# Loads and gathers of the expert stage moved into the end of the attention stage, its table built between its first products, and empty rows of far blocks skipped

## The chip, the core and the metric

The kernel runs on one core of a Trainium2 chip, as one launch. Its engines run their own instruction streams and meet at semaphores: TensorE (PE, with its weight loads as PEld), VectorE (DVE), ScalarE (ACT), GpSimd (POOL) and SyncE (SP), which only issues DMAs here. GpSimd issues the indirect DMAs (gathers, scatters, adds). The metric is device time in microseconds, the median of the timed runs; lower is better. Matrix products run in fp32r, each fp32 operand split into a high part (ScalarE copies it to fp32r) and a low part (VectorE subtracts), so a product of two fp32 matrices is three matmuls.

## What is computed

One layer over x (16 batches of 128 tokens, width 512) and a context of 2048 rows per batch: x plus cross-attention, x plus self-attention (16 heads), and x plus a mixture of 32 experts with a shared expert. What the change touches is the last part:

```
scores = softmax(xf @ Wg); weights, indices = top_k(scores, 4)
for e in range(32):
    pos = nonzero(pair_expert == e, size=1024, fill_value=P)
    xg  = xf[tok]                                   # the expert's tokens
    out = (silu(xg @ W1[e]) * (xg @ W3[e])) @ W2[e] * w[:, None]
    y   = y.at[tok].add(out)
z = (silu(xf @ Ws1) * (xf @ Ws3)) @ Ws2
return y + z
```

xf is the normalised x, 2048 tokens, and each of the 8192 (token, expert) pairs goes to one expert.

## The kernel before

Three stages follow one another, each a block of its own; at the end of a block every engine executes a DRAIN and all meet before the next block begins.

**Stage one**, `cross_attention` (L86), is not touched.

**Stage two**, `self_attention_and_routing` (L806), works on four groups of four batches (`step(g, more)` on each engine). In a group TensorE projects keys, values and queries, scores and mixes, then does the shared expert (`shared_up`, `shared_down`, L1605 and L1617) while VectorE routes: `choose` (L1341) takes the four best experts and the counts so far, a matmul on TensorE (`rank_pairs`, L1598) gives each pair its rank within its expert, and `place` (L1368) turns ranks into slots. VectorE's order in a group is `shared_inner(0)`, `hidden_low(0)`, `choose`, `shared_inner(1)`, `hidden_low(1)`, `place` (L1463 to 1471). Then GpSimd scatters the (token, weight) pairs into the DRAM table `pair_of_slot`, 16 indirect DMAs of 128 pairs (L1087), and waits for them. Per expert the first 256 slots are "kept" (two blocks of 128 rows, always computed), the rest is "far". The tables are filled beforehand with empty entries whose weight is 0 and whose token is one of 256 dummy rows behind the real ones (L1046, L1047), so an empty row is gathered and added like any other. SP stores the normalised rows (`normed_rows`) and the running result (`out`).

**Stage three**, `experts` (L1716), runs over 64 kept blocks (two for each expert, `kept_turn`) and then over as many far blocks as are needed, rounded up to pairs (`turns_of_table`, L1796). Its head: SP loads `near_pair` (the tokens and weights of the kept blocks), two constants and the weights of four experts (1.5 MB each, ring `w_raw` of RING = 4); GpSimd makes some constants and issues six gathers (AHEAD = 6) into the ring `xg` of eight; TensorE and VectorE build a small table that says which far blocks exist (L2022 to 2049 and L2161 to 2167, fifteen steps counted by `table_steps`); SP, having waited for the table, fetches the pairs of seven far blocks (L1828) and then refills weights as slots come free. A block j is: `turn_x` (transpose of the gathered rows, PE L2132), `x_high` and `x_low`, `go_up` (12 matmuls), `gate_of` and `inner`, `turn_h`, `h_high` and `h_low`, `go_down` (6 matmuls), `y_out` (ACT L1957, times the pair weight), and the add of y to the tokens' rows of `out` by an indirect DMA with accumulation (POOL L1872). The stages of neighbouring blocks overlap: at step j TensorE does `turn_x(j+3)`, `go_up(j+2)`, `turn_h(j+1)`, `go_down(j)`.

For far blocks the order of queues matters. GpSimd's step n issues `gather_far(n + 6)`, which waits for that block's pairs, and then `add_far(n)`, which waits for y and for every earlier add. SP's step n loads the weights of block n + 4, waits until the adds before block n have landed, and fetches the pairs of block n + 7. ScalarE's order in a step is `x_high(j+3)`, `w2_high` of the next block, `w13_high` of block n + 3, `gate_of(j+2)`, `h_high(j+1)`, `y_out(j)`.

## Time and profile before

| | us |
|---|---|
| median of 3 timed runs | 1646.14 (1645.64 to 1650.95) |
| profiled execution, device time | 1655.06 |
| its span, first to last instruction | 1652.9 |
| stage two from / stage three from | 672.0 / 1165.98 |
| busy in the span: PE, DVE, ACT, POOL | 1482.7, 1092.6, 919.2, 474.8 |
| share of the span: PE, DVE, ACT, POOL | 90%, 66%, 56%, 29% |

The page cuts the span into 40 slices and gives the busy tenths of each engine in it:

```profile
PE   3899999999999999499999999998399999998674
POOL 0111111112122110200220400403266666676442
PEclk9899999999999999699999999999599999999877
DMA  7767676666666663522021111110678999999776
```

A digit is a tenth of a slice of 41.3 us. PE is at 9 nearly everywhere; slices 17 (stage one to two), 28 and 29 (two to three) and the last four stand out. PEclk is the granted TensorE clock, in tenths. The DMA line is low through stage two and high in stage three, where each expert's weights are streamed.

### The profile page before, as it was taken

To read this page: it belongs to the slowest core of one execution; us is meant where nothing else is said; L and a number is where in the kernel's file an instruction comes from. 1 tells how busy PE (TensorE), PEld (TensorE's weight loads), DVE (VectorE), ACT (ScalarE), POOL (GpSimd) and SP (SyncE) were. 2 spreads that over 40 slices of the span, in tenths; PEclk is the share of its full clock that TensorE was granted. 3 is DMA by queue.
4 is the path that set the end of the run, shared out by engine and by line. 5 is a ranking of instruction groups with operands and counts; after the bars stand their busy time and mean duration, and the time that the engine had idled before them with its cause. 6 is when DMAs were issued, how large, how long until landed. Compare 5 with 4: busy or idle time off the path is not lost. (4 is left out here: it accounts for less than half of the span.)

```text
span 1652.9 us, 25718 instructions
## 1 busy us (share of the span) xinstructions
PE 1482.7 (90%) x7276; PEld 1203.7 (73%) x7276; DVE 1092.6 (66%) x1679; ACT 919.2 (56%) x1590; POOL 474.8 (29%) x400
## 2 busy tenths in 40 slices
PE   3899999999999999499999999998399999998674
PEld 2677777778778777378888888886287887877553
DVE  5788887887888885546546456264376777766654
ACT  5677677767777774244253262261265666666543
POOL 0111111112122110200220400403266666676442
PEclk9899999999999999699999999999599999999877
DMA  7767676666666663522021111110678999999776
GB/s 243 248 234 229 229 227 227 230 225 231 218 216 228 228 229 121 193 67 65 29 54 44 51 38 38 52 46 33 247 216 240 268 264 264 261 254 256 252 219 199
DMA packets 101759, 298.13 MB, mean 180 GB/s; under 512 B 16882, under 2 KB 34291, under 8 KB 94547
## 3 DMA queue, kind: packets, MB, share of 16 engines
q1 hardware_dynamic: 81714, 255.06, 45.4%
q0 software_dynamic: 20000, 42.55, 12.1%
q8 instruction: 19, 0.31, 0.1%
q14 instruction: 26, 0.20, 0.0%
HBM read 254.77 MB, written 34.41 MB: 175 GB/s over the span
## 5 line engine op out<-in xcount | busy, mean ns | idle before, releaser
L506 DVE TENSOR_TENSOR xa_ctx_lo<-xa_raw,xa_ctx_hi 128x1024 fp32r<-128x1024 f32 x256 | 338.3, 1347 | 58.6 <-ACT xa_ctx_hi L358 57.9
L358 ACT ACTIVATE xa_ctx_hi<-xa_raw 128x1024 fp32r<-128x1024 f32 x256 | 266.0, 1060 | 135.3 <-DMA xa_raw<-ctx_cols 60.6
L2052 DVE TENSOR_TENSOR ex_w_lo<-ex_w_raw,ex_w_hi 128x1024 fp32r<-128x1024 f32 (+1 forms) x96 | 169.6, 1769 | 77.9 <-ACT ex_w_hi L1923 76.4
L81 PE MATMUL ex_up<-ex_w_hi,ex_xT_hi 128*128 128x512 f32 x320 | 140.9, 440 | 31.0 <-DVE ex_w_lo L2052 28.5
L1872 POOL DMA_INDIRECT out<-ex_y,ex_near_pair x64 | 133.0, 2078 | 117.2 <-ACT ex_y L1957 66.0
L1923 ACT ACTIVATE ex_w_hi<-ex_w_raw 128x1024 fp32r<-128x1024 f32 (+1 forms) x96 | 143.2, 1496 | 35.6 <-DMA ex_w_raw<-W_expert 35.6
L308 POOL TENSOR_TENSOR xa_var_eps<-xa_mean_var,xa_eps_pow 128x1 f32<-128x1 f32 x16 | 3.0, 190 | 468.6 <-DVE xa_mean_var L525 468.6
L82 PE MATMUL ex_up<-ex_w_lo,ex_xT_hi 128*128 128x512 f32 x320 | 133.0, 416 | 0.0
L83 PE MATMUL ex_up<-ex_w_hi,ex_xT_lo 128*128 128x512 f32 x320 | 132.4, 414 | 0.0
L81 PE MATMUL xa_scores<-xa_ctx_hi,xa_cw_hi 128*128 128x512 f32 x256 | 102.6, 401 | 6.7 <-DVE xa_cw_lo L506 6.7
L81 PE MATMUL xa_summed<-xa_ctx_hi,xa_probsT_hi 128*128 128x512 f32 x256 | 106.8, 417 | 0.3
L83 PE MATMUL xa_summed<-xa_ctx_hi,xa_probsT_lo 128*128 128x512 f32 x256 | 100.8, 394 | 0.0
L82 PE MATMUL xa_scores<-xa_ctx_lo,xa_cw_hi 128*128 128x512 f32 x256 | 100.7, 394 | 0.0
L82 PE MATMUL xa_summed<-xa_ctx_lo,xa_probsT_hi 128*128 128x512 f32 x256 | 100.6, 393 | 0.0
L83 PE MATMUL xa_scores<-xa_ctx_hi,xa_cw_lo 128*128 128x512 f32 x256 | 100.5, 392 | 0.0
L81 PEld LDWEIGHTS ex_up<-ex_w_hi,ex_xT_hi 128*128 128x128 f32 x320 | 64.6, 202 | 46.0 <-issue 33.9
L2052 DVE TENSOR_TENSOR ex_xT_lo<-ex_turn,ex_xT_hi 128x512 fp32r<-128x512 f32 x81 | 55.6, 686 | 61.1 <-ACT ex_xT_hi L1923 61.0
L1140 ACT ACTIVATE sa_probs<-sa_scores,sa_neg_max 128x128 f32<-128x128 f32 x256 | 72.5, 387 | 23.5 <-DVE sa_neg_max L1286 23.3
L1869 POOL DMA_INDIRECT ex_xg<-normed_rows,ex_near_pair x64 | 75.0, 1171 | 21.6 <-issue 19.2
L1957 ACT ACTIVATE ex_y<-ex_down,ex_near_pair 128x512 f32<-128x512 f32 x64 | 44.0, 688 | 63.8 <-PE ex_down L83 62.7
L83 PEld LDWEIGHTS ex_up<-ex_w_hi,ex_xT_lo 128*128 128x128 f32 x320 | 64.3, 201 | 16.2
L1923 ACT ACTIVATE ex_xT_hi<-ex_turn 128x512 fp32r<-128x512 f32 x81 | 47.9, 592 | 50.2 <-PE ex_turn L2132 49.5
(303 smaller groups left out, 3797.0 us busy)
## 6 DMA issues: line engine op xcount, KB each, us to landing
ex_w_raw<-W_expert SPq DMA_DIRECT2D x50, 1536.0 KB, 8.6
xa_raw<-ctx_cols SPq DMA_DIRECT2D x128, 512.0 KB, 4.7
xa_raw<-ctx_rows SPq DMA_DIRECT2D x128, 512.0 KB, 4.5
out<-sa_acc SPq DMA_DIRECT2D x18, 256.0 KB, 2.0
xa_x_in<-x SPq DMA_DIRECT2D x16, 256.0 KB, 5.3
xa_raw<-W_lT SPq DMA_DIRECT2D x8, 512.0 KB, 4.3
x_rows<-xa_x SPq DMA_DIRECT2D x16, 256.0 KB, 5.2
normed_rows<-sa_xn_second SPq DMA_DIRECT2D x16, 256.0 KB, 2.0
```

What stands on the lines that cost most here:

```text
L81: nc.tensor.matmul(out, sh, mh, start=first, stop=False)
L82: nc.tensor.matmul(out, sh, ml, start=False, stop=False)
L83: return nc.tensor.matmul(out, sl, mh, start=False, stop=last)
L308: nc.gpsimd.tensor_tensor(var_eps[:], mean_var[:, 1:2], eps_pow[:, 0:1], ALU.add).then_inc(rstd_steps.sem, 1)
L358: return nc.scalar.activation(out, src, ACT.Copy)
L506: return V.tensor_tensor(out, raw, hi.bitcast(F32), ALU.subtract)
L1140: last = nc.scalar.activation(probs[:, h, :], S[:, c, r * P:(r + 1) * P], ACT.Exp, bias=neg_max[:, h:h + 1])
L1869: pool.indirect_dma_start(xg[:, u, :], None, normed, bass.IndirectOffsetOnAxis(ap=pairs, axis=0)).then_inc(gathered[u], 16)
L1872: pool.indirect_dma_start(out, bass.IndirectOffsetOnAxis(ap=pairs, axis=0), y[:, u, :], None, compute_op=ALU.add).then_inc(added, 16)
L1923: return nc.scalar.activation(out, src, ACT.Copy)
L1957: nc.scalar.activation(y[:, u, :], down[u % 2][:], ACT.Copy, scale=weight).then_inc(y_done.sem, 1)
L2052: return V.tensor_tensor(out, raw, hi.bitcast(F32), ALU.subtract)
```

## The change

- **Shared room.** Constants (`ident`, `before`), `near_pair`, the weight ring and the gather ring become shared between stages two and three. The weight ring lies over stage two's `wqk` and `wv`, the gather ring over its `probs` and `probsT`.
- **Last group of stage two.** After the normalised rows are stored, SP loads the weights of experts 0 to 3 once the last projections are done. After the scatters have landed it loads `near_pair`, and GpSimd issues two gathers (EARLY = 2) before the block ends. VectorE runs `choose` before `hidden_low(0)` and `place` before `shared_inner(1)`, and TensorE does the rank matmul in the middle of `shared_up(2, 0)`.
- **Head of stage three.** The loads are gone. ScalarE and VectorE split the first weights before the first x. The table is built between the first products: its first matmul after `go_up(0)`, the second after `go_up(1)`, the third after `turn_h(0)`.
- **Far blocks.** Empty far slots hold an index outside the tables (2 * ROWS_OUT); gather and add have a bounds check and skip such rows. Slots of unused blocks keep the dummy rows. Pairs are fetched 6 blocks ahead (LEAD), no longer 7, after a wait for one add fewer; GpSimd issues `add_far(n)` before `gather_far(n + 6)`.

The diff, cut to its core:

```diff
@@ stage two, memory and setup @@
+        wqk = [m.sb("wqk_hi", [P, KD, 2 * D], F32R), m.sb("wqk_lo", [P, KD, 2 * D], F32R)]
+        wv = [m.sb("wv_hi", [P, KD, D], F32R), m.sb("wv_lo", [P, KD, D], F32R)]
+        probs = m.sb("probs", [P, H, P])
+        probsT = m.sb("probsT", [P, H, P])
+        ident, before, expert_count = shared.ident, shared.before, shared.expert_count
...
-            nc.gpsimd.iota(empty_far[:, :, 0].rearrange("p (a n) -> p a n", a=2), pattern=[[0, 2], [1, P]], base=TOKENS, channel_multiplier=0)
+            nc.gpsimd.iota(empty_far[:, :, 0].rearrange("p (a n) -> p a n", a=2), pattern=[[0, 2], [1, P]], base=2 * ROWS_OUT, channel_multiplier=0)
+            nc.gpsimd.iota(empty_block[:, :, 0], pattern=[[1, P]], base=TOKENS, channel_multiplier=0)
@@ stage two, SP @@
+                if not more:
+                    sp.wait_ge(v_done.sem, v_done.value(g, G))
+                    sp.wait_ge(qk_done.sem, qk_done.value(g, CQ))
+                    for v in range(RING):
+                        sp.dma_start(shared.w_raw[:, v, :], W_expert[v]).then_inc(shared.weights_landed[v], 16)
                 for j in range(G):
                     sp.wait_ge(acc_done.sem, acc_done.value(g, j + 1))
...
+            sp.wait_ge(scattered.sem, scattered.value(NG - 1, 16 * G * TOPK))
+            sp.dma_start(shared.near_pair[:].rearrange("p n two -> p (n two)"), pair_of_slot[0:FAR].rearrange("(p n) two -> p (n two)", p=P))\
+                .then_inc(shared.near_landed, 16)
@@ stage two, GpSimd, after the last step @@
+            for j in range(2):
+                pool.wait_ge(normed_stored[j].sem, normed_stored[j].value(NG - 1, 16 * G // 2))
+            pool.wait_ge(mixed_done.sem, mixed_done.value(NG - 1, 2 * G))
+            pool.wait_ge(shared.near_landed, 16)
+            pool.nop(nofuse=True)
+            for j in range(EARLY):
+                pool.indirect_dma_start(shared.xg[:, j, :], None, normed_out, bass.IndirectOffsetOnAxis(ap=shared.near_pair[:, j, 0:1], axis=0))\
+                    .then_inc(shared.gathered[j], 16)
@@ stage two, VectorE, last group @@
+                    choose(g)
+                    hidden_low(g, 0)
+                    place(g)
+                    shared_inner(g, 1)
+                    hidden_low(g, 1)
@@ stage two, TensorE, last group @@
+                    shared_up(g, 2, 0, ks=range(KD // 2))
+                    rank_pairs(g)
+                    shared_up(g, 2, 0, ks=range(KD // 2, KD))
@@ stage three, SP @@
-            sp.dma_start(near_pair[:].rearrange("p n two -> p (n two)"), pair_of_slot[0:FAR].rearrange("(p n) two -> p (n two)", p=P)).then_inc(near_landed, 16)
-            sp.dma_start(ident[:], ident_in).then_inc(const_landed, 16)
-            sp.dma_start(before[:], before_in).then_inc(const_landed, 16)
-            for v in range(RING):
-                sp.dma_start(w_raw[:, v, :], W_expert[v]).then_inc(weights_landed[v], 16)
...
-            for n in range(ROWS - 1):
+            for n in range(LEAD):
                 fetch_pair(n, n)
...
-                sp.wait_ge(added, n * 16 + 16 * STATIC)
+                sp.wait_ge(added, n * 16 + 16 * (STATIC + LEAD + 1 - ROWS + (u == 0)))
                 sp.nop(nofuse=True)
-                fetch_pair(n + ROWS - 1, (u + ROWS - 1) % ROWS)
+                fetch_pair(n + LEAD, (u + LEAD) % ROWS)
@@ stage three, GpSimd @@
-                gather(u, far_pair[:, u, 0:1])
+                pool.indirect_dma_start(xg[:, u, :], None, normed, bass.IndirectOffsetOnAxis(ap=far_pair[:, u, 0:1], axis=0),
+                                        bounds_check=ROWS_OUT - 1, oob_is_err=False).then_inc(gathered[u], 16)
...
-                add_to_tokens(u, far_pair[:, u, 0:1])
+                pool.indirect_dma_start(out, bass.IndirectOffsetOnAxis(ap=far_pair[:, u, 0:1], axis=0), y[:, u, :], None,
+                                        bounds_check=ROWS_OUT - 1, oob_is_err=False, compute_op=ALU.add).then_inc(added, 16)
...
-            for j in range(AHEAD):
+            for j in range(EARLY, AHEAD):
                 gather_kept(j, j)
...
+                add_far(n, u)
                 gather_far(n + AHEAD, a, i * 16 + 16 * ((u + AHEAD) // ROWS + 1))
-                add_far(n, u)
@@ stage three, ScalarE and VectorE, head @@
+            w13_high(0, 0, 16, None)
             x_high(0, 0)
-            w13_high(0, 0, 16, None)
...
+            w13_low(0, 0)
             x_low(0, 0)
-            w13_low(0, 0)
             x_low(1, 1)
             w2_low(0, 0)
+            dve.wait_ge(setup, 1)
+            count_blocks()
             x_low(2, 2)
             w13_low(1, 1)
             inner(0, 0)
+            place_blocks()
             h_low(0, 0)
             inner(1, 1)
+            write_table()
@@ stage three, TensorE, head @@
             turn_x(0, 0, 16)
             turn_x(1, 1, 16)
             go_up(0, 0, 0, 0)
+            pe.wait_ge(setup, 1)
+            nc.tensor.matmul(counted_ps, shared.expert_count[:], ones[:], start=True, stop=True).then_inc(table_pe, 1)
             turn_x(2, 2, 16)
             go_up(1, 1, 0, 0)
+            pe.wait_ge(table_steps, 3)
+            nc.tensor.matmul(first_ps, before[0:E, 0:E], blocks[:], start=True, stop=True).then_inc(table_pe, 1)
             turn_h(0, 0)
+            pe.wait_ge(table_steps, 11)
+            nc.tensor.matmul(table_ps, ones[0:E, :], parts[:], start=True, stop=True).then_inc(table_pe, 1)
             pe.wait_ge(table_steps, 16)
```

## Rows read from the trace of the kernel before

**Rows 1.** Busy by window: length, PE, PEld, DVE, ACT, POOL; clock; DMA share; GB/s.

```profile
1170.00:1180.00 10.00, 2.20 (x8) 1.05 (x8) 2.68 (x13) 1.60 (x2) 6.73 (x8) 0.50 1.00 417
1375.00:1400.00 25.00, 25.00 (x125) 20.29 (x125) 16.88 (x26) 16.62 (x26) 15.38 (x11) 1.00 0.95 264
1575.00:1600.00 25.00, 17.50 (x69) 13.68 (x68) 14.24 (x18) 11.56 (x17) 12.64 (x7) 0.81 0.73 220
```

**Rows 2.** Timeline of POOL at the boundary: start, length, operation, idle before and releaser.

```profile
1158.22 0.97 POOL L1087 DMA_INDIRECT pair_of_slot<-sa_pair,sa_scatter_to  x1 [0.30 <-issue]
1165.98 0.10 POOL L1861 MEMSET ex_ones<- 128x1 f32 x1 [6.79 <-POOLq L812]
```

**Rows 3.** GpSimd's DRAIN ending stages two and three: ns min/median/max, first and last start.

```profile
L812 POOLq DRAIN  x1: 5295/5295/5295, 1160.4 to 1160.4; - x1
...
L1724 POOLq DRAIN  x1: 3899/3899/3899, 1647.4 to 1647.4; - x1
```

**Rows 4.** The chain that ended last, in the tail: start, us until landing.

```profile
1530.92 9.70 DMA out<-ex_y,ex_far_pair
...
1541.39 4.97 DMA out<-ex_y,ex_far_pair
...
1641.73 1.56 POOL out L1872
```

**Rows 5.** DMA issues from 1640 on: the last add, us to landing.

```profile
out<-ex_y,ex_far_pair POOLq DMA_INDIRECT x1, 4.5
```

**Rows 6.** DMA issue and wait at the head of stage three: to landing; start of gather.

```profile
ex_xg<-normed_rows,ex_near_pair POOLq DMA_INDIRECT x8, 13.7
...
ex_near_pair<-pair_of_slot SPq DMA_DIRECT2D x1, 64.0 KB, 2.2
...
1169.11 1.00 POOL L1869 DMA_INDIRECT ex_xg<-normed_rows,ex_near_pair  x1 [2.45 <-DMA ex_near_pair<-pair_of_slot]
```

**Rows 7.** Timeline of PE at the head of stage three.

```profile
1183.22 0.77 PE L81 MATMUL ex_up<-ex_w_hi,ex_xT_hi 128*128 128x512 f32 x1 [2.37 <-issue]
...
1194.67 1.06 PE L2132 MATMUL ex_turn<-ex_ident,ex_xg 128*128 128x128 f32 x4
```

**Rows 8.** Timeline of DVE in the last group of stage two.

```profile
1126.41 0.28 DVE L1345 COPY sa_logits<-sa_work 128x128 f32<-128x128 f32 x1
...
1134.29 0.68 DVE L1373 TENSOR_TENSOR sa_ranked<-sa_one_hot,sa_work 128x512 f32<-128x512 f32 x1
```

**Rows 9.** Timeline of PE there: the rank matmul.

```profile
1131.83 0.38 PE L1602 MATMUL sa_work<-sa_taken,sa_before 128*128 128x128 f32 x2
```

**Rows 10.** From 1530 on, landing of gathers, then of adds.

```profile
DMA to landing us min/median/max: 4.6/6.0/7.0
...
DMA to landing us min/median/max: 4.5/7.5/9.7
```

**Rows 11.** Timeline of ACT and DVE at the head of stage three: splits of w13.

```profile
1178.89 1.90 ACT L1923 ACTIVATE ex_w_hi<-ex_w_raw 128x2048 fp32r<-128x2048 f32 x1
...
1191.15 2.29 DVE L2052 TENSOR_TENSOR ex_w_lo<-ex_w_raw,ex_w_hi 128x2048 fp32r<-128x2048 f32 x1 [1.11 <-ACT ex_w_hi L1923]
```

**Rows 12.** The page's costliest groups: count, busy us, mean ns.

```profile
L2052 DVE TENSOR_TENSOR ex_xT_lo<-ex_turn,ex_xT_hi 128x512 fp32r<-128x512 f32 x81 | 55.6, 686 | 61.1 <-ACT ex_xT_hi L1923 61.0
```

**Rows 13.** Timeline of DVE and SP: the table's first step, the pair fetches.

```profile
1169.13 0.14 DVE L2024 COPY ex_count<-ex_down 32x1 f32<-32x1 f32 x1 [15.93 <-PE ex_down L2163]
...
1174.16 6.99 SPq L1819 DMA_DIRECT2D ex_far_pair<-pair_of_slot  x7
```

**Rows 14.** Timeline of POOL and PE in a wait among the kept blocks.

```profile
1228.60 3.63 POOL L1872 DMA_INDIRECT out<-ex_y,ex_near_pair  x1 [0.30 <-issue]
...
1242.54 1.12 PE L2132 MATMUL ex_turn<-ex_ident,ex_xg 128*128 128x128 f32 x4 [2.53 <-DMA ex_xg<-normed_rows,ex_near_pair]
```

**Rows 15.** Waits of POOL from 1530 on: us in total, times, longest.

```profile
POOL out L1872 <- DMA out<-ex_y,ex_far_pair: 37.9, 10, 6.6
...
POOL out L1872 <- ACT ex_y L1957: 6.2, 2, 4.2
```

More of the change, by code:

```diff
@@ L13 @@
 from contextlib import ExitStack
+from dataclasses import dataclass
 import concourse.bass as bass
@@ L784 @@
 NG = B // G
+HE = 256
+KH = HE // P
+W13 = KD * 2 * HE
+W2 = KH * D
 TOKENS = B * P
@@ L1040, in _ @@
             nc.gpsimd.memset(acc[:, 1, :], 0.0)
+            nc.gpsimd.memset(empty_block.bitcast(F32), 0.0)
             nc.gpsimd.memset(empty_near[:].bitcast(F32), 0.0)
@@ L1603, in rank_pairs, with shared_up @@
                 nc.tensor.matmul(out, ones[:], earlier[:].rearrange("p j e -> p (j e)"), start=False, stop=True).then_inc(ranks_done.sem, 1)
-            def shared_up(g, c, part, tokens=slice(0, G * P)):
+            def shared_up(g, c, part, tokens=slice(0, G * P), ks=range(KD)):
                 if c < 2:
@@ L1610, in shared_up @@
                 cs = slice((part * CF + c) * P, (part * CF + c + 1) * P)
-                for k in range(KD):
+                for k in ks:
                     last = product(nc, S[:, 2 * (c % 2) + part, tokens], (ws13[0][:, k, cs], ws13[1][:, k, cs]),
@@ L2077, in h_low, with count_blocks @@
                 low(hT_lo[:, u % 2, :], h_turn[u % 2][:, 0:HE], hT_hi[:, u % 2, :]).then_inc(hT_lo_done.sem, 1)
+            def count_blocks():
+                dve.wait_ge(table_pe, 1)
+                V.tensor_copy(count[:], counted_ps).then_inc(table_steps, 1)
+                dve.wait_ge(table_steps, 1)
+                V.tensor_scalar(over[:], thresholds[:], count[:], None, ALU.is_lt).then_inc(table_steps, 1)
+                dve.wait_ge(table_steps, 2)
+                V.reduce_sum(blocks[:], over[:], AX.X).then_inc(table_steps, 1)
@@ L2159, in go_down @@
                 last.then_inc(down_done.sem, 1)
-            pe.wait_ge(const_landed, 32)
-            pe.wait_ge(setup, 1)
-            nc.tensor.matmul(counted_ps, expert_count[:], ones[:], start=True, stop=True).then_inc(table_pe, 1)
-            pe.wait_ge(table_steps, 3)
-            nc.tensor.matmul(first_ps, before[0:E, 0:E], blocks[:], start=True, stop=True).then_inc(table_pe, 1)
-            pe.wait_ge(table_steps, 11)
-            nc.tensor.matmul(table_ps, ones[0:E, :], parts[:], start=True, stop=True).then_inc(table_pe, 1)
             turn_x(0, 0, 16)
```

125 lines of the change are left out of this document (65 added, 60 removed).

## Prediction

> **What bounds the kernel now.** I read the page's slices first, then busy time by window, then the boundary between stages two and three on each engine, then the last 120 us. In the middle of stage three TensorE is busy 25.0 of 25 us at full clock, with 125 matmuls [rows 1]: a block of 128 rows (4 turns of x, 12 up, 2 turns of h, 6 down, 24 in all) costs 4.86 us of matmuls, and nothing outside TensorE can be gained there. Two stretches are different. Just after the boundary TensorE is busy 2.2 of 10 us at a granted clock of 0.50 (its lower level, 1.2 GHz), and in the tail (the far blocks, pairs beyond 256 per expert) 17.5 of 25 us [rows 1]. The gain can come only from these two, and the start gains only what stays gained until TensorE runs back to back.
>
> **The boundary.** Stage two is ended by GpSimd alone: 16 scatters at 1.27 us each, the last issued at 1158.22 [rows 2]. Its DRAIN begins at 1160.4, when the last scatter has landed (2.2 us after its issue), and takes 5.3 us; at the kernel's end a DRAIN takes 3.9 us from 1647.4, after an add issued at 1641.73 that landed in 4.5 us [rows 3 to 5]. Both end some 5.1 to 5.3 us after the last software DMA lands, so I take 5.2 us after landing as the price. Stage three then starts at 1165.98 (call it E0) [rows 2]. near_pair takes 2.2 us, but the first gathers land late because four weight loads, 6.3 MB, run beside them: the gathers' median is 13.7 us [rows 6]. The first up-product starts at 1183.22 = E0 + 17.2, and turn_x(3), from which blocks follow regularly, at 1194.67 = E0 + 28.7 [rows 7].
>
> **Part 1, scatters earlier.** VectorE in the last group does hidden_low(0) before choose. Choose starts at 1126.41 and could start when shared_inner(0) ends, at 1125.1: 1.3 us earlier, so the counts are ready at 1130.0. Its ranks matmul now stands at 1131.83 behind twelve products at 0.233 us; after six it stands at 1130.4. The ranked product, now at 1134.29 behind shared_inner(1) and hidden_low(1), can run at 1131.05 [rows 8, 9]. So the scatters move 3.2 us forward. The cost: shared_inner(1) now comes after place, its h_steps at about 1135.6 instead of 1132.8, and shared_up(3,0), due at 1135.0, waits 0.7 us. That delays stage two's last matmuls by 0.7 us, to about 1153, under scatters that run to 1156. Nothing.
>
> **Part 2, work moved ahead of the block end.** The four weight loads follow normed_out on SP's queue, from about 1116; at the 417 GB/s of the start window they need 15 us, to 1131 [rows 1]. The accumulator stores behind them are due only at 1146.5. Cost nothing while they end before the scatters; if not, the scatters land later by part of the overlap. Then SP waits for the scatters (landed at 1157.2), loads near_pair (2.2 us), GpSimd needs 0.9 us from its landing to the first gather [rows 6], issues at 1160.4 and 1161.6, and the second lands between 2.2 us (a scatter) and 4.6 us (the fastest far gather) later [rows 2, 3, 10]; I take 3.3, as no weights run beside it: 1164.9. DRAIN then ends at 1170.1 and stage three starts at about 1170.2, that is **4.2 us later** than now. Bounds: if DRAIN counts from the moment GpSimd reaches it, 1168; if the gather lands slowly, 1171.5. The setup work added in stage two (a memset and an iota of one partition) is two short instructions on GpSimd, of the kind that takes 0.1 us at the head of stage three [rows 2], in front of its wait for the first moments. Nothing.
>
> **Part 3, the first blocks of stage three**, from the new start t0. Weights and two gathers have landed. ScalarE's w13_high takes 1.9 us, VectorE's w13_low 2.29 and x_low 0.69 [rows 11, 12]: go_up(0) starts at t0 + 4.95 and, partly at the lower clock as now (4.86 us until the next turn), ends at t0 + 9.8. Now the moved table work bites. VectorE stands at count_blocks until TensorE's count matmul behind go_up(0) (t0 + 10.1), and x_low(2) and w13_low(1) are queued behind it: count 0.6, then turn_x(2), x_high(2), w13_high(1) until 13.1, w13_low(1) until 15.4, inner(0) until 16.2. place_blocks adds 1.45 us, the table matmul 0.9, h_low and inner(1) 1.3 beside it, write_table 0.7: together what the table takes now, 5.0 us from the count at 1169.13 to SP's first fetch, 1.1 of them SP's, plus the turns between [rows 13]. TensorE waits for the table before turn_x(3): t0 + 19.7, against E0 + 28.7 now. So 9.0 us are gained within the stage, 4.2 given back at the boundary: **4.8 us net**, bounds 2.5 and 7.5. SP also waits for the table, then issues six pair fetches (seven took 6.99 us [rows 13]), and only then the refill for expert 4, about t0 + 26 = 1196, landing by 1206 if it takes 10 us (a whole gather in the thick of the loads took 13.7). ScalarE wants it one ring step before expert 4, about 1209. Covered by 3 us; if gone, TensorE waits for the difference. The kept blocks then run as now, with their own gather waits (one of 2.53 us at 1242.54 [rows 14]).
>
> **Part 4, the tail.** Thirteen far blocks and one made up to a pair. From the issue of the first add (1530.92) to that of the last (1641.73) are 13 intervals, 110.8 us, 8.52 each [rows 4]. GpSimd waited for the previous add in ten cases (37.9 us), for y in two (6.2) [rows 15]. Adds are a chain: a landing, 7.5 us in the median, then 0.7 to start the next (the first landed at 1540.62, the second was issued at 1541.39) [rows 4, 10]. The change skips empty rows, in the gathers and adds. The reference's inputs route 75, 90, 7, 74, 8, 15, 57, 80, 59, 11, 40, 23 and 47 tokens to the thirteen blocks: 586 of 1664 rows, 35%; the fourteenth keeps its full dummy rows. No row of the trace shows a skipped row. Lower end: no add is shorter, and only the waits for y go, since SP's gate on `added` is one add looser and weights come earlier: 4.6 us (6.2 less two starts). Upper end: the part of a landing that rows cost (7.5 less a scatter's 2.2, that is 5.3) shrinks to 35%, 3.4 us per add, an interval of 5.1; but VectorE needs 2.29 for w13, half of it for w2, 0.69 for x and three operations of some 0.4 = 5.4 us per far block [rows 11, 12], so I stop at 5.8: 110.8 - 75.4 = 35 us. The real rows are the first ones of each block, so the busiest DMA engine may keep its share in full blocks and lose it in the five with at most 23. Between far ends I take the middle, **20 us**.
>
> The Trainium skill, DMA: Bandwidth & Descriptors, section The descriptor swizzle, gives each DMA engine four neighbouring partitions and the four that lie 32 further on. By that rule an add of 33 rows or more still has an engine with 8 rows, and only the five small blocks halve: 5 x 2.65 + 4.6 = 18 us, 1623 in place of my 1621. No row of this trace shows which engine carries which row.
>
> The turned order (add before gather) queues each gather behind add_far's wait. GpSimd issues gather(n+6) about 2 us after add(n); it lands in 6.0 us (median) [rows 10], and y three blocks on needs 5.5 us of work: 13.5 us plus 0.7 for three intervals, 4.8 each. TensorE waits for that only below 4.8. Nothing.
>
> **Sum.** The profiled execution: 1655.06 us, span 1652.9. Minus 4.8 and 20: 1630.3, span 1628. The median of the three timed runs is 1646.14, 8.9 us lower; the gains are waits, not rates, so I subtract the same 24.8: **1621 us**.
>
> **Rivals.**
> - *Skipped rows save no latency.* For it: the fixed and per-engine parts may be all of it. 4.8 + 4.6 = 9.4 less: 1637.
> - *Adds shrink with their rows*, and the tail becomes bound by VectorE and weights. For it: the last add, with few weights beside it, landed in 4.5 us and a scatter of 8-byte rows in 2.2 [rows 2, 3, 5]; so bytes matter. 4.8 + 35: 1606.
> - *The start gives nothing and adds stay as long*: DRAIN waits out the gathers to beyond 1174, which eats the 9.0. 1646.1 less the 4.6: 1641.5.
> - *Slower: late gathers in the kept blocks.* The wait at 1242.54 came from an add whose issue stretched to 3.63 us and a gather behind it; it cost TensorE 2.53 us of wait [rows 14] and six matmuls at the lower clock, 0.2 each: 3.8 us. The block rhythm against the DMAs changes with the start. With a tail that gains only 4.6, four more such waits make 15.2 - 9.4 = 5.8 us more, 1652; with my tail it takes eight. For it: a few smaller ones exist now. Against: nothing in the loop over kept experts is changed.
>
> **Chances.** Forecast 0.43; no shorter adds 0.24; fully shorter 0.18; nothing gained 0.08; slower 0.07. A measurement of this kernel tells about 0.3% (4.9 us) from no change. Faster 0.85 (the first three), within 0.3% 0.08, slower 0.07. The forecast's own range is 1612 to 1630; with both neighbours 1602 to 1642 leaves out the slower case and half of the nothing case.
>
> **What would show it.** DRAIN of stage two ending near 1170, the first up-product near 1175, turn_x(3) near 1190. Table work between products. In the tail: median landing of far adds near 6, intervals near 7; right, if small blocks land faster than full ones. Wrong: if far adds still take 7.5; if GpSimd waits mainly for y there (then compute or weights bind); if expert 4's weights land after 1209; if the sum of gather waits in kept blocks grows.

## The result, and the profile after

The changed kernel takes **1638.07 us** (median of 13 runs, 1633.68 to 1648.43), the kernel before 1650.95 us beside it (13 runs, 1645.64 to 1657.62): a ratio of **0.9932, 95% interval [0.9912, 0.9952]**, 11 us less (the two medians differ by 12.9). The forecast was 1621, 25 less than its base of 1646.14, the median of the first three runs. Measured again beside two sets of experiments, the ratio was 0.992 [0.9892, 0.9948] and 0.994 [0.992, 0.996]. The profiled execution took 1637.43 us, span 1635.6.

Runs of one kernel scatter by some 20 us, and much of that arises in stages one and two: in this profile the matmuls of the last group, up to the first one that the change moves, stand 4.04 us later than in the profile of before. So I compare durations within a stage, and count from the first scatter of the last group, called s (1138.34 before, 1139.19 after). That scatter comes 3.2 us earlier once the 4.04 are taken off, as forecast.

**The boundary.** GpSimd's timeline, then its DRAIN (length in ns, then its start); they answer [rows 2, 3]:

```profile
1159.16 0.97 POOL L1107 DMA_INDIRECT pair_of_slot<-sa_pair,sa_scatter_to  x1 [0.30 <-issue]
1164.11 0.99 POOL L1125 DMA_INDIRECT xg<-normed_rows,shared_near_pair  x1 [3.97 <-DMA shared_near_pair<-pair_of_slot]
1165.40 0.97 POOL L1125 DMA_INDIRECT xg<-normed_rows,shared_near_pair  x1 [0.30 <-issue]
...
1172.09 0.10 POOL L1906 MEMSET ex_ones<- 128x1 f32 x1 [5.72 <-POOLq L819]
```

```profile
L819 POOLq DRAIN  x1: 7464/7464/7464, 1164.4 to 1164.4; - x1
```

The queue reaches the DRAIN at 1164.4, while the first gather is being written and the second is still to come; the DRAIN ends at 1171.9, 5.5 us after the second gather's writing is over (1166.37). Stage three starts at s + 32.9; before it was s + 27.6. With scatters 3.2 us earlier the net delay is 2.1 us, where 4.2 was forecast.

**The head of stage three.** TensorE's timeline, to set beside [rows 7]:

```profile
1177.42 0.80 PE L82 MATMUL ex_up<-ex_w_hi,ex_xT_hi 128*128 128x512 f32 x1 [2.90 <-DVE ex_xT_lo L2070]
...
1189.89 0.80 PE L2227 MATMUL ex_down<-ex_parts,ex_ones 32*1 32x193 f32 x2 [0.63 <-DVE ex_parts L2119]
1191.85 0.47 PE L2187 MATMUL ex_turn<-shared_ident,xg 128*128 128x128 f32 x1 [1.16 <-DVE ex_table L2128]
```

The first up-product starts 5.3 us after stage three (forecast 4.95), turn_x(3) 19.8 us after it (forecast 19.7), waiting for the table at the end. Against the first scatter turn_x(3) moved from s + 56.3 to s + 52.7; with the 3.2 us that is **6.9 us gained** by the head.

**The tail.** The chain that ended last, as in [rows 4]: start and landing time of the first eight far adds.

```profile
1518.71 9.60 DMA out<-ex_y,ex_far_pair
...
1529.15 9.47 DMA out<-ex_y,ex_far_pair
...
1539.45 3.58 DMA out<-ex_y,ex_far_pair
...
1543.86 10.44 DMA out<-ex_y,ex_far_pair
...
1555.12 4.53 DMA out<-ex_y,ex_far_pair
...
1560.46 9.78 DMA out<-ex_y,ex_far_pair
...
1571.08 4.54 DMA out<-ex_y,ex_far_pair
...
1576.44 7.35 DMA out<-ex_y,ex_far_pair
```

First to last add issue is 105.56 us, before 110.81: **5.3 us gained** in this pair of profiles where 20 was forecast (below, six profiles with the new far blocks give 107.8 in the mean, three with the old ones 109.6). All fourteen landings together: 3.6 minimum, 7.5 median, 10.4 maximum (before 7.5 median, [rows 10]):

```profile
DMA to landing us min/median/max: 3.6/7.5/10.4
```

The blocks with 7 and 8 real rows are the third and fifth add above (3.58 and 4.53), but the seventh, with 57 rows, also landed in 4.54. SP's timeline says what the long ones have in common:

```profile
1556.64 0.34 SPq L1869 DMA_DIRECT2D w_raw<-W_expert  x1
...
1561.81 0.34 SPq L1869 DMA_DIRECT2D w_raw<-W_expert  x1
...
1572.97 0.35 SPq L1869 DMA_DIRECT2D w_raw<-W_expert  x1
1585.96 0.34 SPq L1869 DMA_DIRECT2D w_raw<-W_expert  x1
```

A weight load lands in 6.3 to 9.2 us here. The adds at 1560.46 (9.78) and 1576.44 (7.35) were issued with a load in flight; those at 1555.12 and 1571.08 (4.5 each) into idle queues, 1.5 to 1.9 us ahead of a load. Each load is released by a landed add, so it meets the next one. The add at 1584.63 took 8.0 us though the load was asked for only 1.3 us after it. What tells it from the add at 1555.12 (4.53, its load 1.52 us after it) is the end of GpSimd's writing of the add, 1.56 us after the issue in both: at 1584.63 the load was asked for 0.2 us before that end, at 1555.12 less than 0.05 before it. From GpSimd's timeline, the two adds:

```profile
1555.12 1.56 POOL L1940 DMA_INDIRECT out<-ex_y,ex_far_pair  x1 [6.48 <-DMA out<-ex_y,ex_far_pair]
...
1584.63 1.56 POOL L1940 DMA_INDIRECT out<-ex_y,ex_far_pair  x1 [3.18 <-DMA out<-ex_y,ex_far_pair]
```

This holds in all thirteen profiles of this study that have full weight loads and all landings. Where the writing was short (under 1.75 us) and no load in flight at the issue, ten adds whose load was asked for 1.32 to 1.40 us after the issue landed in 6.4 to 9.4 us, and 41 whose load came at 1.52 us or later in 3.3 to 5.2. Of all 182 far adds, the 108 with a load asked for over 0.15 us before the end of the writing, and still in flight then, landed in 9.0 us in the median (one in 5.2, the others in 6.0 to 11.7), the other 74 in 4.7 (3.3 to 6.0). That is a sorting of rows; no run moved a load by these tenths of a microsecond alone.

The waits from 1518 on (us in total, times, longest), beside [rows 15]:

```profile
POOL out L1940 <- DMA out<-ex_y,ex_far_pair: 50.9, 12, 6.5
...
PE ex_turn L2187 <- DMA xg<-normed_rows,ex_far_pair: 24.1, 7, 6.0
...
ACT ex_w_hi L1970 <- DMA w_raw<-W_expert: 5.1, 2, 3.8
```

In this profile the waits for y are gone, and GpSimd waits for the previous add more than before (50.9 against 37.9 us). TensorE now waits 24.1 us for gathered far rows, a wait that the tail of before does not have.

### The profile page after: what moved, and what is told of

It is laid out like the page before. It is cut to its first block and busy times, and to the rows that moved or that the text cites. A ratio compares the mean times of both kernels' runs of the same rounds, so it can differ in the third digit from the quotient of the medians.

```text
span 1635.6 us, 25745 instructions
## 1 busy us (share of the span) xinstructions
PE 1483.3 (91%) x7276; PEld 1203.6 (74%) x7276; DVE 1094.4 (67%) x1679; ACT 919.4 (56%) x1590; POOL 478.7 (29%) x402
## 3 DMA queue, kind: packets, MB, share of 16 engines
q0 software_dynamic: 20000, 38.14, 11.4%
## 5 line engine op out<-in xcount | busy, mean ns | idle before, releaser
L2070 DVE TENSOR_TENSOR ex_w_lo<-w_raw,ex_w_hi 128x1024 fp32r<-128x1024 f32 (+1 forms) x96 | 170.0, 1772 | 70.8 <-ACT ex_w_hi L1970 69.1
L1917 POOL DMA_INDIRECT out<-ex_y,shared_near_pair x64 | 137.0, 2141 | 104.3 <-ACT ex_y L2004 49.7
L1970 ACT ACTIVATE ex_w_hi<-w_raw 128x1024 fp32r<-128x1024 f32 (+1 forms) x96 | 141.9, 1493 | 29.3 <-PEq L819 24.2
L2187 PE MATMUL ex_turn<-shared_ident,xg 128*128 128x128 f32 x324 | 53.0, 290 | 43.1 <-DMA xg<-normed_rows,ex_far_pair 24.1
L2187 PEld LDWEIGHTS ex_turn<-shared_ident,xg 128*128 128x128 f32 x324 | 41.2, 148 | 59.2 <-DMA xg<-normed_rows,ex_far_pair 25.9
L2004 ACT ACTIVATE ex_y<-ex_down,shared_near_pair 128x512 f32<-128x512 f32 x64 | 44.0, 688 | 63.8 <-PE ex_down L84 63.8
L1914 POOL DMA_INDIRECT xg<-normed_rows,shared_near_pair x62 | 71.2, 1148 | 18.9 <-issue 18.9
```

The costliest lines, as they stand in the source:

```text
L1914: pool.indirect_dma_start(xg[:, u, :], None, normed, bass.IndirectOffsetOnAxis(ap=pairs, axis=0)).then_inc(gathered[u], 16)
L1917: pool.indirect_dma_start(out, bass.IndirectOffsetOnAxis(ap=pairs, axis=0), y[:, u, :], None, compute_op=ALU.add).then_inc(added, 16)
L1970: return nc.scalar.activation(out, src, ACT.Copy)
L2004: nc.scalar.activation(y[:, u, :], down[u % 2][:], ACT.Copy, scale=weight).then_inc(y_done.sem, 1)
L2070: return V.tensor_tensor(out, raw, hi.bitcast(F32), ALU.subtract)
L2187: last = nc.tensor.transpose(turn[u % 2][:, k * P:(k + 1) * P], xg[:, u, k * P:(k + 1) * P], ident[:])
```

## The experiments

Theory A: a far add's landing is set by what runs beside it (the weight load, and VectorE's use of SBUF while GpSimd writes descriptors), hardly by its rows. Theory B: skipping did shorten the adds and something else took it back. Each ratio is to the kernel before on the same chip; "tail" is the time from the first to the last far add's issue in the profile.

### The parts

`e1_noskip`: empty slots point at dummy rows again.

```diff
-            nc.gpsimd.iota(empty_far[...], pattern=[[0, 2], [1, P]], base=2 * ROWS_OUT, channel_multiplier=0)
+            nc.gpsimd.iota(empty_far[...], pattern=[[0, 2], [1, P]], base=TOKENS, channel_multiplier=0)
```

> The changed kernel, but an empty slot of a far block points again at a dummy row inside the tensor, so all 128 rows of every far gather and far add are moved; the orders, the lead of 6 and the head stay. Theory A (a far add's landing is set by a fixed time, by GpSimd's descriptor writing and by the weight load that starts beside it, hardly by its rows): no change against the changed kernel, ratio to before 0.993 plus or minus 0.002, far adds land in 7.0 to 7.7 us in the mean. Theory B (skipping did shorten the adds, and something else in the tail took that back): 8 to 12 us longer than the changed kernel, ratio 0.998 to 1.000, far adds in the mean above 8.3 us.

Measured 1646.82 us, 0.9989 [0.9966, 1.0012]; tail 111.7 us. The ratio is the one of theory B, the mean landing (7.5 us) the one of theory A. The tail is 1.5 to 6 us longer than in the six profiles with skip and this order (below): the skip is worth something, though not by shortening the long adds (those that met a load): nine of the fourteen last 9.1 us in the mean here, eight or nine last 8.6 to 9.5 in the changed kernel's three profiles.

`e2_oldorder`: gather before add.

```diff
-                add_far(n, u)
                 gather_far(n + AHEAD, a, i * 16 + 16 * ((u + AHEAD) // ROWS + 1))
+                add_far(n, u)
```

> The changed kernel with each far gather issued ahead of the add of its step again, skip and lead of 6 kept. Theory A: the gathers come earlier, so the waits of TensorE for gathered far rows (24 us in the changed kernel's tail) nearly go, but the adds still form the chain: time within 2 us of the changed kernel, ratio 0.992 to 0.995. Rival C (the new order costs what the skip gained, because gathers queued behind the adds are late): 5 to 12 us less than the changed kernel, ratio 0.986 to 0.990.

Measured 1643.83 us, 0.9965 [0.9941, 0.9989]; tail 105.5 us. The ratio is above both forecasts, and its interval overlaps the changed kernel's: the time gives no sign that the old order is better. TensorE's wait for far gathers falls to 7.1 us:

```profile
PE ex_turn L2187 <- DMA xg<-normed_rows,ex_far_pair: 7.1, 4, 2.6
```

`e3_head_only` (far addresses, order and lead as before) and `e4_tail_only` (the kernel before with only those changed).

```diff
-    LEAD = 6
+    LEAD = 7
...
-                sp.wait_ge(added, n * 16 + 16 * (STATIC + LEAD + 1 - ROWS + (u == 0)))
+                sp.wait_ge(added, n * 16 + 16 * STATIC)
...
-                pool.indirect_dma_start(out, ..., y[:, u, :], None, bounds_check=ROWS_OUT - 1, oob_is_err=False, compute_op=ALU.add)
+                add_to_tokens(u, far_pair[:, u, 0:1])
```

> The earlier scatters, the early weights and gathers and the table between the first products alone; the far blocks' addresses, order and pair lead as before. Theory A: head worth 5 to 7 us, ratio 0.996 plus or minus 0.001; with the tail-only kernel the two sum up to the changed kernel's 0.993. Rival D (the head is worth nothing or is eaten by the kept blocks): ratio 0.999 to 1.001.

> The kernel before with the skipped empty rows, add before gather and the lead of 6 alone; both boundaries as before. Theory A: 4 to 6 us from waits that go, ratio 0.997 plus or minus 0.0015, far adds 7.0 to 7.7 us in the mean as before. Rival (the tail gives nothing at all and the head gives all 11): 1.000. My forecast's step taken alone (20 us of the tail) would be 0.988, which the changed kernel's time already speaks against unless the head costs.

The head alone: 1644.49 us, 0.997 [0.9945, 0.9995], tail 109.8. The tail alone: 1650.03 us, 1.0004 [0.9982, 1.0026], tail 109.2. The head fits theory A, the tail its rival, that it gives nothing. Their product, 0.9974, is a smaller gain than the whole's 0.993, so I measured whole and parts side by side, with a new part, the head with skipped rows but the old order and lead:

> The changed kernel unaltered, beside its parts on one chip. Measured twice so far, 0.9932 and 0.992. If it holds on this chip too: 0.991 to 0.995. If the gain differs from chip to chip or with the scatter of the runs: 0.995 to 0.999, as its variants gave in the other two calls.

> The earlier scatters, the early loads and the table between the products, and the skipped rows; gather before add and the pair lead of 7 as before. If the skip carries the tail's 5 us: as the changed kernel, within 2 us, first to last add 104 to 107 us. If order and lead are needed for it: as the head alone, 0.996 to 0.998, first to last add 108 to 112 us.

> The head alone, beside the changed kernel. Parts that sum: 5 to 6 us more than the changed kernel (0.996 to 0.998 if that is 0.993), first to last add 109 to 111 us. If the head carries nearly all: within 2 us of the changed kernel.

| kernel | median us | ratio, 95% | tail us |
|---|---|---|---|
| whole change (f1) | 1641.35 | 0.994 [0.992, 0.996] | 110.2 |
| head and skip, old order (f2) | 1640.63 | 0.9945 [0.9928, 0.9961] | 103.8 |
| head alone (f3) | 1642.29 | 0.996 [0.9941, 0.998] | 108.2 |

The head carries 5 to 7 us in both measurements and the tail's edits at most some 3: the medians of f1 and f3 are 0.9 us apart, the ratios 0.002, with intervals that overlap, so this is not told from nothing. The tails of all profiles show more: with rows moved and the old order 110.8, 109.8 and 108.2 (before, e3, f3; mean 109.6); with rows skipped and the old order 105.5 and 103.8 (e2, f2; 104.7); with rows skipped and add first 105.6, 106.3, 110.2, 108.8, 107.0 and 109.2 (after, r1, f1, e5, e6, e4; mean 107.8). So the tails suggest that the skip gives 4 to 5 us (in the new order 111.7 to 107.8) and that add before gather takes about 3 of them back. With single profiles of each this is a mean over few, not an interval: the changed kernel's own three range over 4.6 us, and the times don't show it (f1 0.994, f2 0.9945; e2 0.9965).

### What an add waits for

`r1_after_again`, the changed kernel as the control:

> The changed kernel unaltered, beside the following ones on one chip. If 11 us is its worth: ratio 0.993 plus or minus 0.002 again. If the first measurement was flattered by scatter of the runs (head alone 0.997, tail alone 1.000): 0.996 to 0.998. Its far adds should again take about 105 us from first to last issue.

1637.97 us, 0.992 [0.9892, 0.9948], tail 106.3.

`p1_noweights`:

```diff
-                sp.dma_start(w_raw[:, s, :], W_expert[bass.ds(expert, 1)]...).then_inc(weights_landed[s], 16)
+                sp.dma_start(w_raw[:, s, 0:64], W_expert[bass.ds(expert, 1), :, 0:64]...).then_inc(weights_landed[s], 16)
```

> The changed kernel, but of the weights of the far blocks' experts only 64 of 3072 columns are loaded in the loop over far blocks (the rest of the products there use what an earlier expert left). Theory A (the weight load started by each landed add is what stretches the next add): far adds land in 4.5 to 5.5 us, TensorE and VectorE then bind at about 6 us per block: first to last add 70 to 80 us, the kernel 25 to 35 us shorter than the changed one. Rival B (a landing is long of itself, or through GpSimd's wait for the port beside VectorE): long landings of 8 us and more stay in half of the adds, first to last add above 95 us, the kernel at most 10 us shorter.

1603.1 us, 0.9703 [0.9661, 0.9745]: 35 us less than the control. Tail 75.9 us, 5.84 per add. The landings of its far adds, and GpSimd's waits from 1515 on:

```profile
DMA to landing us min/median/max: 3.5/4.4/4.9
```

```profile
POOL out L1940 <- ACT ex_y L2004: 24.7, 9, 4.4
POOL out L1940 <- DMA out<-ex_y,ex_far_pair: 7.7, 3, 2.6
```

The chain of adds is gone; y binds. Theory A's strong form holds: with the load taken away no add lands later than 4.9 us, so the 7 to 10 us landings are the weight load's doing. Not all of the 35 us need be the adds' share: the waits of ScalarE for weights go too, 5.1 us in the changed kernel's tail.

`p3_noweights_allrows` tells what rows cost when nothing runs beside them (p1 with e1's edit):

> The kernel whose far blocks load only 64 of 3072 columns of weights (1603.1 us, first to last far add 75.9 us, small blocks' adds landing in 3.5 to 3.7 us, larger ones in 4.2 to 4.9), now with all 128 rows moved in every far gather and add. Theory A (rows price about 1.2 us of a landing for blocks with few real rows and nothing where half are real): every add lands in 4.5 to 5.0 us, the tail stays at 75 to 78 us because y binds it there, the time within 3 us of 1603. Rival B (without weights beside it a full add costs 2 us and more over a skipped one, and the forecast's size was right for that case): landings above 5.5 us, tail above 80 us.

1608.2 us, 0.9737, tail 79.7. From its chain, the adds of the blocks with 8 and with 15 real rows, both moving 128 (in p1, without their empty rows, they land in 3.6 and 3.9):

```profile
1540.75 4.88 DMA out<-ex_y,ex_far_pair
...
1546.46 5.51 DMA out<-ex_y,ex_far_pair
```

Counted from the end of GpSimd's writing, to leave out what that adds, a full add lands in 3.2 us; in p1 blocks with 40 real rows or more take 3.0 in the mean (those with 57 and more 3.0 to 3.4, those with 40 and 47 2.7) and those with 23 or fewer 2.1. So skipping saves 1.2 us in five adds and about 0.2 in eight, under 8 us over the tail, and the forecast's 20 is out of reach even where no weights run. Landings stay at or below 5.5 us except where GpSimd's writing is stretched. Theory A holds, a little less strongly than written (means 5.25 against 4.25, tail 3.7 us longer).

`p2_shortlow`: in the far blocks VectorE's low parts of the weights cover 128 columns.

```diff
-                w2_low(n + E + 1, (u + 1) % RING)
-                w13_low(n + E + 3, (u + 3) % RING)
+                w2_low(n + E + 1, (u + 1) % RING, 128)
+                w13_low(n + E + 3, (u + 3) % RING, 128)
```

> The changed kernel, but in the far blocks VectorE computes the low parts of w13 and w2 for 128 columns only (of 2048 and 1024), so VectorE's operations with two operands in SBUF nearly go; all transfers stay. If those operations hold up GpSimd's writing of descriptors: no far add's issue above 1.7 us (six of fourteen now, up to 3.7), first to last add about 1.5 us per stretched issue shorter, 95 to 100 us. If the stretch comes from the DMA queues being full: stretched issues stay at four to eight, and the tail within 4 us of 105.

1637.06 us, 0.9914 [0.9881, 0.9947], tail 101.2 us, 5 less than the control's 106.3. First the changed kernel: one far add and the VectorE operation beside it, from the two timelines (start, length).

```profile
1576.44 3.65 POOL L1940 DMA_INDIRECT out<-ex_y,ex_far_pair  x1 [2.43 <-DMA out<-ex_y,ex_far_pair]
```

```profile
1576.35 2.29 DVE L2070 TENSOR_TENSOR ex_w_lo<-w_raw,ex_w_hi 128x2048 fp32r<-128x2048 f32 x1 [0.58 <-ACT ex_w_hi L1970]
```

Then all far adds of p2 (ns minimum, median, maximum of GpSimd's part):

```profile
L1940 POOL DMA_INDIRECT out<-ex_y,ex_far_pair x14: 1552/1565/1573, 1522.7 to 1623.9; - x14
```

GpSimd's writing took 3.65 us where VectorE's split of w13 lay over it, and 1.57 us where nothing did. With the split gone no writing is stretched, with all transfers kept. So what stretches the writing is shown apart from the loads. What it costs is not: the whole takes as long as the control (1637.06 against 1637.97), the 5 us of tail are one profile against another, and p2 leaves out VectorE's work as well. In p3 seven adds are stretched, in p1 none, and the traces say when. In all profiles together 489 adds to the tokens' rows, kept and far, have a writing above 1.7 us, and in each VectorE had begun such a split 0.05 to 2.05 us before; the writing ends 1.4 to 1.5 us after the split does. Here that is 1578.64 and 1580.09. A split that begins once the writing is under way stretches nothing.

`i1_trim`: weights are loaded only for blocks that exist.

```diff
             def step(n, u, i):
-                fetch_weights(n + RING, u % RING)
+                with sp.If(n + RING < blocks_used):
+                    fetch_weights(n + RING, u % RING)
+                with sp.If(n + (RING + 1) > blocks_used):
...
+                    sp.dma_start(w_raw[0:1, u % RING, 0:64], W_expert[0][0:1, 0:64]).then_inc(weights_landed[u % RING], 16)
```

> The changed kernel, but SP loads a far block's weights only where that block exists; for the blocks beyond the last (the load is asked four blocks ahead, so in the last four or five steps) it moves 64 numbers instead of 1.5 MB. The output is unchanged. Theory A: the last four adds that now have such a load beside them (8.0, 7.7, 9.0 and 6.4 us) land in 4.5 to 5.5 us: 10 to 13 us shorter than the changed kernel, ratio to before 0.985 to 0.988. Rival B (rows, issue and port set the landing): under 4 us shorter, 0.991 or above.

**1625.97 us, 0.9845 [0.9813, 0.9878]**: 12 us less than the control on the same chip, as theory A had it (its ratio just below the forecast's 0.985). GpSimd's last adds, from which the useless loads are gone:

```profile
1592.81 1.56 POOL L1947 DMA_INDIRECT out<-ex_y,ex_far_pair  x1 [1.52 <-DMA out<-ex_y,ex_far_pair]
1599.18 1.57 POOL L1947 DMA_INDIRECT out<-ex_y,ex_far_pair  x1 [2.84 <-ACT ex_y L2011]
1604.16 1.56 POOL L1947 DMA_INDIRECT out<-ex_y,ex_far_pair  x1 [2.05 <-ACT ex_y L2011]
1610.42 1.57 POOL L1947 DMA_INDIRECT out<-ex_y,ex_far_pair  x1 [2.83 <-ACT ex_y L2011]
```

The last three wait for y, 5 to 6.4 us apart, as in p1. Both kernels load weights four blocks ahead without asking whether the block exists: five loads of 1.5 MB for nothing, four of them beside the adds at 1584.63 to 1611.80, which took 6.4 to 9.0 us in the changed kernel and on which the end waits.

### Other ways to take the load out of the adds' way

`i2_small_packets`: on i1, each load as six transfers of 512 columns.

```diff
+                for c in range(0, W13 + W2, 512):
+                    sp.dma_start(w_raw[:, s, c:c + 512], W_expert[bass.ds(expert, 1), :, c:c + 512]...).then_inc(weights_landed[s], 16)
```

> The kernel with weights loaded only for far blocks that exist (1625.97 us, ratio 0.9845), and each of its weight loads in the loop over far blocks made as six transfers of 512 columns, 2 KB per partition, instead of one with 12 KB per partition; same bytes. Theory F (an add waits in each DMA engine behind large packets of weights, taking turns with them): contended adds fall from 7.2 to 10.3 to about 6, first to last add from 91 to 78 to 84 us, ratio 0.977 to 0.980. Rival (the engines share by bytes, or the add's own round trips are what takes long): landings within 0.5 us of now, ratio 0.983 to 0.986; SP's six issues per load could also delay it, up to 0.987.

1654.16 us, 1.0028 [1.0005, 1.0052], yet the tail is 89.2 us against i1's 91.2. So smaller packets did not help the adds by more than a single profile tells, and theory F gets no support; the landings of single adds are missing from this trace. The loss lies behind the last add (1607.24): the span ends 49 us after it, where i1's ends 11 after. In the stretch 1612 to 1655 the profile has hardly any work but this queue (packets, MB, share):

```profile
q14 instruction: 22, 0.18, 1.4%
```

One instruction-fetch packet of 8 KB every 2 us. I read it as SP jumping over the unused turns of its loop, whose body had grown by twelve transfers a step; i1 shows one such packet after its last add. The link is argued, not tried.

`i3_weights_ungated`: on i1, each load asked one block earlier in SP's order, so the wait for adds no longer stands ahead of it.

```diff
-            for n in range(RING):
-                fetch_weights(n, n)
+            for n in range(RING + 1):
+                fetch_weights(n, n % RING)
...
-                    fetch_weights(n + RING, u % RING)
+                    fetch_weights(n + (RING + 1), (u + 1) % RING)
```

> The kernel with weights loaded only for far blocks that exist, and each such load asked for one block earlier in SP's order, so that it starts when its room is free and no more when the add two back has landed. Theory G (the lock of load to add makes each add meet a load): weights run ahead, loads end sooner, first to last add 80 to 87 us instead of 91, ratio 0.979 to 0.983. Rival (room in the ring frees at the adds' rhythm anyway, the same bytes meet the same number of adds): 89 to 93 us, ratio 0.983 to 0.987.

1622.69 us, 0.9829 [0.9775, 0.9882], tail 87.7: in the direction of theory G, not apart from i1.

`i4_one_dummy_row`: on i1, the block that stands for none keeps one dummy row.

```diff
-            nc.gpsimd.iota(empty_block[:, :, 0], pattern=[[1, P]], base=TOKENS, channel_multiplier=0)
+            nc.gpsimd.iota(empty_block[:, :, 0], pattern=[[2 * P, P]], base=TOKENS, channel_multiplier=0)
```

> The kernel with weights loaded only for far blocks that exist, and the block that stands for no block keeps one dummy row in place of 128 (its gathers, up to seven, and one add move one row). Theory A (rows hardly set anything): within 2 us, first to last add 89 to 92 us, the end after the last add 1 us shorter (10.3 instead of 11.4), ratio 0.982 to 0.986. Rival (the useless gathers' traffic also stretches adds): 3 to 6 us shorter, ratio 0.980 to 0.982.

1627.02 us, 0.9845 [0.9816, 0.9874], tail 90.2: no change. Rows hardly set anything here either. (The end after the last add stayed at 11.4 us, not 10.3: the last add landed sooner, in 2.9 us, but that does not set the end.)

`i5_ungated_one_row`: i3 and i4 together.

> Both on top of loading only the weights of existing blocks: each load asked one block earlier in SP's order, and one dummy row in the block that stands for none. If the earlier load is worth the 3 us of its first look: ratio 0.980 to 0.982, 1618 to 1621 us. If that was scatter of the runs: as the kernel with one dummy row alone, 0.983 to 0.986.

**1620.93 us, 0.9825 [0.9793, 0.9857]**, tail 86.2, the best kernel of the study: 1.7% under the kernel before, where the change alone gives 0.6 to 0.8%. Whether ungating itself is worth the 3 us between it and i4 stays unproven: twice the same sign, but intervals that overlap.

### The boundary

`e5_early0` and `e6_early4`: no gather, or four, at the end of stage two.

```diff
-EARLY = 2
+EARLY = 0
```

> The changed kernel, but no gather of kept rows is issued at the end of stage two (none instead of two); near_pair and the weights stay there. Read in the profile against the first scatter (s). Changed kernel: stage three starts at s + 32.9, the first up-product at s + 38.2. Theory A (GpSimd's DRAIN ends some 5.5 us after GpSimd has issued its last software DMA or reached the DRAIN): GpSimd reaches it at about s + 25, stage three starts at s + 29.5 to 30.5, gathers land 4 to 5 us later, the up-product at s + 38.5 to 40: the two early gathers are worth 0 to 2 us. Rival E (a DRAIN with no software DMA under way is nearly free): stage three at s + 26 to 27, the up-product at s + 35 to 36: the early gathers cost 2 to 3 us.

> The changed kernel with four gathers at the end of stage two instead of two. Theory A: each further gather moves the end of stage two by its 1.25 us of issue: stage three at s + 35.4, up-product at s + 40.7, the kernel 2 to 3 us longer. If the DRAIN's length follows the landings instead: s + 36.5 and later.

e5: 1641.06 us, 0.9971 [0.9932, 1.001]. e6: 1644.94 us, 0.9977 [0.9951, 1.0003]. The times don't tell them apart, nor from the changed kernel; the profiles do. GpSimd's DRAIN in e5, then in e6:

```profile
L819 POOLq DRAIN  x1: 5304/5304/5304, 1162.3 to 1162.3; - x1
```

```profile
L819 POOLq DRAIN  x1: 9247/9247/9247, 1165.3 to 1165.3; - x1
```

In e5 it takes 5.3 us from when it is reached, as before [rows 3]; in e6 it ends 5.7 us after the last gather is written (1168.84). So its price is 5.3 to 5.7 us after GpSimd's own last work, whether or not a gather is under way. e5's stage three starts at s + 29.6 and its first up-product at s + 36.6, 1.6 us sooner than the changed kernel's s + 38.2. Its turn_x(3), with s at 1138.26:

```profile
1188.77 0.47 PE L2187 MATMUL ex_turn<-shared_ident,xg 128*128 128x128 f32 x1 [1.47 <-DVE ex_table L2128]
```

That is s + 50.5 against s + 52.7: the two early gathers **cost** 2.2 us of the head (in the profiles; the whole time doesn't show it). Theory A's sum for e5 (38.5 to 40) was too late because the gathers, with no weights beside them, landed in 3.3 to 4.2 us. In e6 turn_x(3) stands at s + 55.9.

## Why the prediction was wrong

The miss is 17 us (1638 for 1621). The base was 4.8 us too low: three runs gave 1646.14, thirteen 1650.95. The tail gave 14.7 us less than forecast, the head 2.1 more.

- **Boundary.** Scatters 3.2 us earlier: right. The DRAIN counted from the last landing: wrong. It counts from GpSimd's last work, so stage three started 2.1 us late, not 4.2; inside the bounds given (1168 was the one, 1168.05 is 1172.09 less 4.04).
- **Head.** Right in its steps: up-product at t0 + 5.3 (4.95), turn_x(3) at t0 + 19.8 (19.7), no wait for expert 4's weights. Net 6.9 in place of 4.8, within 2.5 to 7.5, the difference being the DRAIN. The two runs of the head alone gave 5 and 6.6 us.
- **Kept blocks.** Taken as unchanged. From turn_x(3) to the first far add the profiles of before and after differ by 9.4 us, but from s on unchanged code scatters just as much: 376.1 to 388.3 us to the first far add in the kernels with the new head, 384.9 and 392.6 in those with the old. The profile of before was a slow one here: TensorE waits 8.8 us for gathered kept rows in it, 2.4 in the one of after, and 4.3 in e4, which has the old head. The rival of late gathers did not come.
- **Tail: the step that failed is the size of the skip, 20 us for 5 at the most.** I took the 5.3 us between a landing of 7.5 and a scatter's 2.2 as "the part that rows cost", and half of it as gained. p1 shows whose it was: without the weight load the landings are 4.4 in the median with the same rows, and without it and with all rows 5.1. The rows' own part is 1.2 us in small blocks and 0.2 in others. And where the load comes first, the chain waits for it and not for the rows: eight or nine of fourteen adds, with the skip as without. The lower end, "no add is shorter", 4.6 us, was the nearer one. The row that should have spoken was in [rows 5]: the last add, which moves 128 dummy rows, landed in 4.5. I used it for the rival that bytes matter; it said that a full add is short when no load is beside it.
- The Trainium skill's rule (DMA: Bandwidth & Descriptors, The descriptor swizzle) was about right in its shape: in p1 the blocks with at most 23 rows land 1.2 us sooner than full ones, those with 40 and 47 some 0.6, larger ones hardly. (By the rule an engine has all its 8 rows from 36 rows on, not from 33 as I wrote; no block lies between.) The price that I put behind it, 2.65 us each, was the same mis-sized term; p1 and p3 show 1.2.
- **Add before gather, "nothing": not shown to be wrong in time, wrong as to the waits.** I let it bind only below an interval of 4.8 us. But its gather runs beside the weight load (median 6.9 us), and its being one step late makes TensorE wait 24 us and moves VectorE's w13 split to where the adds are issued: six to eight stretched adds instead of two to four. The tails suggest that it gives back about 3 us, the times don't show it. Two links are possible and neither was tried alone: the shifted split (the counts fit; the order was not run with p2's edit), and the pair fetches. In this order an add stands behind a gather that waits for its pairs, for 3.7, 10.1 and 12.2 us in all in the profiles of after, r1 and f1, but 3.0 in f2 and not at all in e2.
- **Bound at 5.8 us per block for an ideal tail: right in size.** p1's interval is 5.84, with GpSimd waiting for y. I had it from VectorE alone; there VectorE and TensorE are equally busy (62.9 and 63.1 of 70 us from 1520 on), so which of them binds is open.
- **Rivals.** "Skipped rows save no latency", 1637, is what came (1638), with 0.24. In part that is luck: its sum of 9.4 us from a base 4.8 too low meets a measured gain of 11 to 13, the head gave 2.1 us more than it took, and small blocks' adds do land sooner.

What stays open: alone the tail's edits measured nothing (1.0004), on top of the head at most about 3 us; the old order was not combined with the trimmed loads; and a load held back until GpSimd has written the add (some 0.3 us) was not tried.

## What to carry to other kernels

Before pricing a shorter transfer, find the row where the same transfer ran with nothing beside it: if it is as short as the scaled one would be, what is to be gained is the neighbour's, not the bytes'. In a loop that prefetches N steps ahead, ask what the last N prefetches are for; here they were five loads of 1.5 MB beside the critical adds, and dropping them (12 us) was worth more than the whole tail edit. When two transfers are released by the same event, look which is asked for first: here 0.1 to 0.2 us decided between landings of 3.3 to 5.2 us and of 6.4 to 9.4. And an order that asks for a fetch one step later is not free just because something else is slower: look for what now stands behind it.

## What the runs showed of the hardware

- An accumulating indirect DMA of 128 rows of 2 KB lands 4.5 to 5.5 us after its issue when no large load runs and its writing is not stretched (p3, and the last add of before); with at most 23 valid rows in 3.5 to 3.9 (p1). Beside a 1.5 MB load that was asked for before the writing ended it takes 6.0 to 11.7 (107 of 108 adds in thirteen profiles), beside one asked for after that 3.3 to 5.2.
- GpSimd's writing of such a DMA takes 1.57 us, and up to 3.7 when VectorE is already in a 2.29 us operation with both inputs in SBUF as it starts; it then ends 1.4 to 1.5 us after that operation (p2: never above 1.573 once those are short).
- GpSimd's DRAIN at a block's end takes 5.3 to 5.7 us after its last work, with or without gathers in flight (before 5.3, e5 5.3, after 5.5, e6 5.7).
